# Attention values computed as the last fills ahead of the first eight scores, instead of between them

## What was changed

The eight value products become eight more fills at the end of the list: they use banks 0 and 1 like the other fills, and VectorE empties all eight. The matmuls, their shapes and the emptying operation stay as they were. GpSimd's wait for the fills that the slots need names the last of the old fills. TensorE's wait for all emptied banks moves from ahead of the first score to a place two scores later, just ahead of the third score and of the first turned maxima. The side banks then serve the output projection alone.

```diff
@@ -288,17 +288,14 @@
     slots_01 = len(fills) - 1
     fills += [("qk", 2, g) for g in range(DUOS)]
     fills += [("both", 0, b) for b in range(len(LINES))]
+    slots_all = len(fills) - 1
+    fills += [("v", g, 0) for g in range(CHUNK)]
     NF = len(fills)
     reads = {2 * DUOS + g: 2 * g + 1 for g in range(DUOS)}
-    reads |= {4 * DUOS: 3 * DUOS - 1, NF - DUOS: 4 * DUOS - 1}
-    by = ["dve" if n % 2 else "act" for n in range(NF)]
+    reads |= {4 * DUOS: 3 * DUOS - 1, slots_all + 1 - DUOS: 4 * DUOS - 1}
+    by = ["dve" if n % 2 or n > slots_all else "act" for n in range(NF)]
     emptied_total = {e: by.count(e) for e in ("act", "dve")}
     emptied_count = {e: [by[:n + 1].count(e) for n in range(NF)] for e in ("act", "dve")}
-    side_count = [CHUNK, 2 * CHUNK]
-
-    def side(c, kind, jj):
-        return c * CHUNK + jj if kind == "v" else 2 * CHUNK + jj
-
     s_xn, s_bias, s_fill, s_emptied = sem("normed"), sem("out_bias"), sem("bank_filled"), {e: sem(f"emptied_by_{e}") for e in ("act", "dve")}
     s_side, s_side_out = sem("side_filled"), sem("side_emptied")
     s_S, s_max, s_turn, s_neg, s_out, s_row = (sem(n) for n in (
@@ -350,7 +347,10 @@
                 return eng.activation(dst, src, ACT.Copy) if offset is None else eng.activation(dst, src, ACT.Identity, bias=offset)
 
             eng.wait_ge(s_fill, c * NF + n + 1)
-            if kind == "xT":
+            if kind == "v":
+                eng.tensor_tensor(v[:, 2 * a:2 * a + 2, :, 0:HD], src[0:T, 0:2 * C].rearrange("p (t h d) -> p t h d", t=2, h=NH),
+                                  chip.vb[:].rearrange("p (h d) -> p h d", h=NH).unsqueeze(1).broadcast_to([T, 2, NH, HD]), ALU.add).then_inc(done, 1)
+            elif kind == "xT":
                 put(xT[:, b, a * DUO:(a + 1) * DUO], src[0:KC, 0:DUO]).then_inc(done, 1)
             elif kind == "qk":
                 put(qk[:, a, b * DUO:(b + 1) * DUO], src[:, 0:DUO], chip.qkb[:, a:a + 1]).then_inc(done, 1)
@@ -390,7 +390,7 @@
                 P_ = c * PAIRS + p
                 if P_ >= BUFS:
                     pool.wait_ge(s_ST, CHUNK * (P_ - BUFS + 1))
-                last = slots_01 if p < 2 else NF - 1
+                last = slots_01 if p < 2 else slots_all
                 for e in ("act", "dve"):
                     pool.wait_ge(s_emptied[e], c * emptied_total[e] + emptied_count[e][last])
                 for hh in range(2):
@@ -507,13 +507,6 @@
                 dve.tensor_reduce(nm[:, g % 2, :, j], banks[0:T, BANK_S:BANK_S + 2, 0:DUO].rearrange("p e (t k) -> p e t k", t=2),
                                   AX.X, ALU.max, negate=True).then_inc(s_max, 1)
 
-            def values(c, jj):
-                dve.wait_ge(s_side, side(c, "v", jj) + 1)
-                dve.tensor_tensor(v[:, 2 * jj:2 * jj + 2, :, 0:HD],
-                                  banks[0:T, BANK_SIDE + jj % 2, 0:2 * C].rearrange("p (t h d) -> p t h d", t=2, h=NH),
-                                  chip.vb[:].rearrange("p (h d) -> p h d", h=NH).unsqueeze(1).broadcast_to([T, 2, NH, HD]),
-                                  ALU.add).then_inc(s_side_out, 1)
-
             def invert(c, p):
                 P_ = c * PAIRS + p
                 dve.wait_ge(s_sum_in, 16 * (P_ + 1))
@@ -544,11 +537,10 @@
                             scale(c - 1, QUADS - 1, (n - slots_01) // 2)
                 for s in range(AHEAD):
                     row_max(c, s)
-                    values(c, s)
                 if c:
                     dve.wait_ge(s_bias, c)
                     for jj in range(CHUNK):
-                        k = side(c, "o", jj)
+                        k = jj
                         dve.wait_ge(s_side, k + 1)
                         add(banks[:, BANK_SIDE + jj % 2], 2 * jj).then_inc(s_side_out, 1)
                         dve.wait_ge(s_side_out, k + 1)
@@ -586,7 +578,12 @@
                 if n >= 2:
                     pe.wait_ge(s_emptied[by[n - 2]], c * emptied_total[by[n - 2]] + emptied_count[by[n - 2]][n - 2])
                 dst = banks[:, n % 2]
-                if kind == "xT":
+                if kind == "v":
+                    for t in range(2):
+                        for kt in range(2):
+                            ins = pe.matmul(dst[0:T, t * C:(t + 1) * C], xT[:, kt, (2 * a + t) * T:(2 * a + t + 1) * T],
+                                            chip.wv[:, kt], start=kt == 0, stop=kt == 1)
+                elif kind == "xT":
                     pe.wait_ge(s_xn, c * DUOS + a + 1)
                     for j in range(4):
                         ins = pe.transpose(dst[0:KC, j * T:(j + 1) * T], xn[:, 4 * a + j, b * KC:(b + 1) * KC], chip.ident[0:T, 0:T])
@@ -633,8 +630,8 @@
                 p, i, buf = place(u)
                 if i % GROUP == 0:
                     pe.wait_ge(s_row, 32 * (u // GROUP + 1))
-                if s == 0:
-                    pe.wait_ge(s_side_out, side_count[0] if c == 0 else 3 * CHUNK)
+                if s == 0 and c:
+                    pe.wait_ge(s_side_out, CHUNK)
                 if u >= 2:
                     pe.wait_ge(s_exp, u - 1)
                 for kt in range(2):
@@ -658,18 +655,6 @@
                                         pr[:, u % PROBS, hh, kt * HW:(kt + 1) * HW], start=kt == 0, stop=kt == 1)
                 ins.then_inc(s_PV, 1)
 
-            def values(c, jj):
-                k = side(c, "v", jj)
-                if jj >= 2:
-                    pe.wait_ge(s_side_out, k - 1)
-                if jj == 0 and c:
-                    pe.wait_ge(s_exp, c * STEPS)
-                for t in range(2):
-                    for kt in range(2):
-                        ins = pe.matmul(banks[0:T, BANK_SIDE + jj % 2, t * C:(t + 1) * C], xT[:, kt, (2 * jj + t) * T:(2 * jj + t + 1) * T],
-                                        chip.wv[:, kt], start=kt == 0, stop=kt == 1)
-                ins.then_inc(s_side, 1)
-
             def project(dst, jj, quads):
                 for t in range(2):
                     for q in quads:
@@ -686,25 +671,24 @@
                         for e in ("act", "dve"):
                             pe.wait_ge(s_emptied[e], c * emptied_total[e] + emptied_count[e][reads[n]])
                     fill(c, n)
-                pe.wait_ge(s_emptied["act"], (c + 1) * emptied_total["act"])
-                pe.wait_ge(s_emptied["dve"], (c + 1) * emptied_total["dve"])
                 for s in range(-AHEAD, STEPS + 2, 2):
+                    if s == 2 - AHEAD:
+                        pe.wait_ge(s_emptied["act"], (c + 1) * emptied_total["act"])
+                        pe.wait_ge(s_emptied["dve"], (c + 1) * emptied_total["dve"])
                     if s == 0 and c:
                         pe.wait_ge(s_scaled_o, c * QUADS * DUOS)
+                        pe.wait_ge(s_exp, c * STEPS)
                         for jj in range(CHUNK):
-                            pe.wait_ge(s_side_out, side(c, "o", jj) - 1)
+                            if jj >= 2:
+                                pe.wait_ge(s_side_out, jj - 1)
                             project(banks[:, BANK_SIDE + jj % 2], jj, range(QUADS)).then_inc(s_side, 1)
                     if s + AHEAD < STEPS:
                         scores(c, s + AHEAD)
-                    if s < 0:
-                        values(c, s + AHEAD)
                     if 0 <= s < STEPS:
                         keyed_scores(c, s)
                         keyed_scores(c, s + 1)
                     if s + AHEAD < STEPS:
                         scores(c, s + AHEAD + 1)
-                    if s < 0:
-                        values(c, s + AHEAD + 1)
                     if s >= 2:
                         weigh(c, s - 2)
                         weigh(c, s - 1)
```

## The program it belongs to

```python
def _L2_conv_ref(x, qkv_w, qkv_b, proj_w, proj_b, rel_pos_h, rel_pos_w):
    ...
    qkv = x.reshape(B, HW, C) @ qkv_w + qkv_b
    ...
    q, k, v = (qkv[0], qkv[1], qkv[2])
    attn = jnp.einsum('bqd,bkd->bqk', q * scale, k)
    ...
    rel_h = jnp.einsum('bhwc,hkc->bhwk', r_q, Rh)
    rel_w = jnp.einsum('bhwc,wkc->bhwk', r_q, Rw)
    attn = (attn.reshape(B * nh, H, W, H, W) + rel_h[:, :, :, :, None] + rel_w[:, :, :, None, :]).reshape(B * nh, HW, HW)
    attn = jax.nn.softmax(attn, axis=-1)
    out = attn @ v
    out = out.reshape(B, nh, H, W, hd).transpose(0, 2, 3, 1, 4).reshape(B, H, W, C)
    out = out @ proj_w + proj_b
    return out
```

## Baseline

| | before |
|---|---|
| median of 3 runs | 2675.31 us (2669.61 to 2685.07) |
| profiled execution, its time and its span | 2670.65 us, 2668.9 us |
| TensorE (PE) busy | 2252.2 us, 84% |
| VectorE (DVE) busy | 1066.1 us, 40% |
| ScalarE (ACT) busy | 815.9 us, 31% |
| GpSimd (POOL) busy | 645.9 us, 24% |

### Its profile

One profiled execution on the slowest core, in us unless ns is written; L12 is line 12 of the kernel. 1 busy time (PEld: TensorE's weight loads), 2 busy tenths in 40 slices (PEclk: granted clock), 3 DMA queues, 4 the chain that ended last, 5 costly groups with the idle time before them and its releaser, 6 DMA issues. The chain is left out here.

```text
span 2668.9 us, 48259 instructions
## 1 busy us (share of the span) xinstructions
PE 2252.2 (84%) x17312; PEld 1942.1 (73%) x17313; DVE 1066.1 (40%) x2375; ACT 815.9 (31%) x1310; POOL 645.9 (24%) x828
## 2 busy tenths in 40 slices
PE   4999997699396897999996699990899997599992
PEld 3776776699275896776876699990676776599992
DVE  4353443422454344453544622225452543622223
ACT  1143152144010342243251145440143152033330
POOL 3142021143100002242121043431332121033440
PEclk9799797599696798999996599995899997599996
DMA  3222025211102200222116111112220225111114
GB/s 96 37 51 47 14 41 140 68 39 39 56 0 58 71 16 5 38 50 45 30 33 193 62 40 40 38 37 77 37 50 17 45 42 141 63 32 40 38 40 119
DMA packets 70469, 141.75 MB, mean 53 GB/s; under 512 B 20153, under 2 KB 55775, under 8 KB 69058
## 3 DMA queue, kind: packets, MB, share of 16 engines
q0 software_dynamic: 30048, 65.86, 11.7%
q1 hardware_dynamic: 39394, 71.66, 9.1%
q10 hardware_dynamic: 896, 2.41, 0.3%
HBM read 83.41 MB, written 25.15 MB: 41 GB/s over the span
## 5 line engine op out<-in xcount | busy, mean ns | idle before, releaser
L1118 PE MATMUL pH_f<-xT_f,own_f 96*128 96x128 f32 (+3 forms) x4224 | 517.3, 280 | 2.0 <-DVE xT_f L1187 2.0
L1118 PEld LDWEIGHTS pH_f<-xT_f,own_f 96*128 96x128 f32 (+1 forms) x4224 | 502.0, 196 | 3.6 <-DVE xT_f L1187 3.6
L507 DVE TENSOR_REDUCE nm_a<-banks_a 98x4 f32<-98x784 f32 x288 | 280.7, 975 | 280.3 <-PE banks_a L620 280.3
L1127 PE MATMUL pY_f<-w,hT_f 128*128 (+1 forms) x2112 | 375.1, 328 | 3.0 <-DVE y_f L1198 3.0
L1127 PEld LDWEIGHTS pY_f<-w,hT_f 128*128 128x128 f32 (+1 forms) x2112 | 339.7, 187 | 4.5 <-issue 4.2
L458 ACT ACTIVATE pr_a<-banks_a 98x784 f32<-98x784 f32 x288 | 236.5, 823 | 336.2 <-PE banks_a L657 169.0
L1165 ACT ACTIVATE hT_f<-pH_f 128x384 f32<-128x384 f32 (+1 forms) x352 | 167.8, 477 | 470.6 <-PE pH_f L1118 470.6
L620 PE MATMUL banks_a<-ka_a,qa_a 48*98 48x196 f32 x2304 | 264.4, 349 | 13.4 <-DVE nm_a L507 6.4
L1093 POOL DMA_INDIRECT expert_rows_out<-y_f,dst x144 | 141.9, 986 | 431.7 <-DVE y_f L1198 422.9
L620 PEld LDWEIGHTS banks_a<-ka_a,qa_a 48*98 48x98 f32 x2304 | 175.8, 167 | 66.3 <-DVE nm_a L507 26.7
L657 PE MATMUL banks_a<-pr_a,v_a 98*17 98x196 f32 x2304 | 217.1, 331 | 5.6 <-ACT oT_a L465 5.6
(11 more groups left out here) (183 smaller groups left out, 2670.6 us busy)
## 6 DMA issues: line engine op xcount, KB each, us to landing
w<-in_L_w_dram SPq DMA_DIRECT2D x6, 4608.0 KB
qa_a<-bias_a POOLq DMA_DIRECT2D x144, 98.0 KB, 4.2
rows_c<-expert_rows_out SPq DMA_DIRECT2D x40, 294.0 KB
qa_a<-qk_a POOLq DMA_DIRECT2D x72, 98.0 KB, 3.9
ka_a<-qk_a POOLq DMA_DIRECT2D x72, 98.0 KB, 4.4
inv_a<-inverses POOLq DMA_DIRECT2D x72, 98.0 KB, 3.0
expert_rows_in<-xn SPq DMA_DIRECT2D x3, 2352.0 KB
rel<-in_L_rel_dram SPq DMA_DIRECT2D x3, 1792.0 KB
```

The lines of the kernel that those rows point to most:

```text
L507: dve.tensor_reduce(nm[:, g % 2, :, j], banks[0:T, BANK_S:BANK_S + 2, 0:DUO].rearrange("p e (t k) -> p e t k", t=2), AX.X, ALU.max, negate ...
L1118: ins = pe.matmul(pH[:, k % 2, g, j * rows:(j + 1) * rows], own[0:kk, k % 2, kt, f:f + P], xT[0:kk, k % 2, kt], start=kt == 0, stop=kt == 1)
L1127: ins = pe.matmul(pY[:, 0:C], hT[:, k % 2, j], w2[:, bass.ds(e * (KF * C) + j * C, C)], start=j == 0, stop=j == KF - 1)
```

## A guess before measuring

TensorE was taken to bound the changed stretch. Four stretches losing 8 us each (32 together), one fall costing 7 more and the first layer about even gave about 37 us slower: 2712 us, range 2684 to 2748.

## Measured

Run time went up by 2.0%.

| | before | after |
|---|---|---|
| median | 2680.19 us (4 runs, 2669.61 to 2693.26) | 2729.20 us (4 runs, 2720.34 to 2733.20) |
| profiled execution's span | 2668.9 us | 2730.3 us |
| TensorE busy | 2252.2 us, 84% | 2263.4 us, 83% |
| VectorE busy | 1066.1 us, 40% | 1066.1 us, 39% |

The change made the kernel slower: the ratio is 1.0205, with a 95% interval of 1.0153 to 1.0257. It has the same matmuls as before, and VectorE is busy for the same time to a tenth of a microsecond, so the 61 us between the two spans are waits and clock.

What follows compares the result with a forecast made beforehand.

Steps and rivals of the forecast that it cites:

- the price of the bare scores: First eight scores of each half: starting 1.99 us apart, 1.08 us idle, eight take 15.9 us.
- The values as fills: Eight value products as fills: still bound by TensorE, 8 x 1.47 = 11.8 us, VectorE's 0.56 us emptying hidden.
- how often the clock falls: Six stretches: half clock in the first layer's two, a fall in one of four others costing 7 us more.
- the sum over the halves: Six stretches: first layer's two about even, four others lose 8 us each, a fall adds 7: about 37 us.
- about even: First layer's two stretches: about 36 us now, 35 after, values at full clock and scores at half.
- a score at half clock: Thinly filled scores in the first layer: 0.9 us more each at half clock, 23 us for eight.
- The rival with the dense values: First layer: dense values prevent both falls, 2 x 8 us return, time ends near 2675 us; chance of faster 0.08.

## Afterwards

### Why the prediction was right, and where its sizes were off

The prediction said slower, by 37 us to 2712 us with a range of 2684 to 2748, and it was: 2729.2 us, ratio 1.0205 (1.0153 to 1.0257), 49 us between the medians.

**The main cause.** The matmuls of the values used to fill the 1.08 us in which TensorE waits for each score's row maximum. All scores share one pair of banks, so without the values each of the eight first scores shows that wait, in each of six halves (three attention layers, two halves of eight images each), and TensorE then also loses its full clock. Three traces separate the two parts. With the values between the scores and only the wait for emptied banks moved, the six attention halves took 998.5 us of the trace and the kernel 2624.4 us. With the values as fills and further matmuls in the gaps, so that the clock stayed at 1.00, the halves took 1049.4 us and the kernel 2676.9: 51 us for the bare waits at full clock. With the values as fills and the gaps empty, the halves took 1104.2 us: 55 us more for the clock. That last trace is the change itself; on the chip of the other two, a kernel that differs from it only in the wait put back took 2723.2 us. Against the kernel before, whose halves took 1043.8 us, the moved wait gave back 45 us, and the new place of the values cost 51 and 55. Giving the first scores two pairs of banks, so that the wait itself shrank, brought the kernel to 2663.9 us although the values stayed fills.

**Right: the price of the bare scores.** Two scores were said to start 1.99 us apart; they do, 1.98 us where the clock held. The values as fills were sized at 1.47 us each and took 1.33: 10.6 us for eight, not 11.8. The 1.47 us had been read as the distance from a product of the values to the following score, and a row of products alone is denser. So with the clock held a half lost 7 us and not the 8 forecast: in a first half of layer 2, the run with filled gaps took 27.6 us from the end of the fills that were there before the change to the keyed scores (those with the keys on the partitions, with which the main loop begins), against 20.6 in the kernel before.

**Off in size: how often the clock falls.** The step that failed is the sum over the halves: layer 0 about even, four others 8 us each, and a fall in perhaps one of them. The clock fell in all six, so in all of the other four. Up to the first keyed scores these lost 11 to 13 us, where 8 was forecast for three of them (32.0 us over the same stretch in a first half of layer 2, against 20.6), although a score at half clock cost 0.7 us more (2.71 us apart against 1.99) and not the 0.9 reckoned. Layer 0 came out near the "about even" that was forecast, 2.6 us more and 4.8 us less, since its two halves had already run at half clock before; in the first half that was partly luck, as its stretch became 4.6 us shorter (31.9 us for 36.5) and the steps behind it 6.8 us longer.

**Missing: what the clock costs behind the scores.** The prediction let the fall end with the eight scores. In the first halves TensorE kept the half clock through the first steps of the main loop: from the first keyed scores to the last weighting they took 109.0 us, and 100.5 in the run with filled gaps at full clock. That is 8.5 us in each of three first halves. In the second halves the output projection follows at once, which is dense, and lost only 1.5 us (17.3 us instead of 15.8 in layer 0), already counted in the 11 to 13. The six halves lost 60 us, not 37; the time still lay inside the range because that reached 73 us above the 2675 us it started from.

**The rival with the dense values was wrong in its second half.** It held that dense values would spare layer 0 its fall. They did keep the clock at 1.00 as long as they ran, but the scores behind them dropped it. What had dropped it in the kernel before was the single wait of 1.16 us ahead of the first score: with only that wait moved, all six halves ran at 1.00 from the first score on, and four runs lay within 3.6 us of each other (2621.3 to 2624.9), where 19 runs of the kernel before lay within 95 us. So the change joined a good part, worth 45 us in the halves (7 us of waits, the rest nearly all clock), with one that costs more.

**What stays open.** Why the 1.16 us wait dropped the clock in layer 0 and not in layers 2 and 3 of the same execution is not shown. Nor is why the clock also fell for 7 to 10 us in the opening fills of some second halves: in layer 3 of the kernel before, and in layer 0 of the run with filled gaps.

### What to carry to other kernels

Independent matmuls that stand in the waits of a serial chain are free there, and become a cost of their own when they are gathered ahead of it: before moving them, read what the engine would do in the gaps that they leave. Price the gaps twice, once as waits and once as clock, and follow the clock past the end of the stretch until it is back. A change of two parts is worth timing part by part: here the smaller part alone was faster by 1.3% (0.5% to 2.2%).

### What the runs showed of the hardware

The granted clock fell from 1.00 (2.4 GHz) to 0.50 (1.2 GHz) with pauses of no more than 1.17 us: the third or the fourth of the eight scores was the first slow one, after two or three pauses of 1.06 to 1.17 us. Matmuls whose results nobody reads kept it up: with six short matmul instructions of the values in each gap TensorE was busy for 16.18 of 16.20 us and held 1.00. The Trainium skill's page "TensorE: Matmul & The Clock Gate", section "A second HAM failure mode: psum-queue depth-cycling", tells of a kernel in which short idles between groups of matmuls make the clock go down and up; the trace here agrees, with the 1.08 us pauses beside it.

Once down, the clock could stay down under full load: in the kernel before, TensorE was busy for 33.0 of 33.0 us in layer 0 at a granted clock of 0.50, with the same mix of scores and values that held 1.00 in layers 2 and 3.
